# ALiBi attention stage of a macaron kernel: q and k features in another memory order, another queue order, value tiles among the projections, the last sums inverted whole

### Which function is being tuned?

```python
def _L0_attn_ref(x, w_qkv, b_qkv, w_out, b_out):
    qkv = jnp.einsum('bsd,od->bso', x, w_qkv) + b_qkv
    q, k, v = jnp.split(qkv, 3, axis=-1)
    ...
    scores = jnp.einsum('bqhd,bkhd->bhqk', q, k) * scale
    slopes = _alibi_slopes(H, ALIBI_BIAS_MAX)
    positions = jnp.arange(1 - S, 1, dtype=jnp.float32)
    alibi = slopes[:, None] * positions[None, :]
    scores = scores + alibi[None, :, None, :]
    scores = jnp.where(causal[None, None, :, :], scores, jnp.float32(-1000000000.0))
    attn = jax.nn.softmax(scores, axis=-1)
    out = jnp.einsum('bhqk,bkhd->bqhd', attn, v).reshape(B, S, D)
    return jnp.einsum('bsd,od->bso', out, w_out) + b_out
...
x = x + 0.5 * _L0_ffn_ref(_layernorm(x, axis=-1), ...)
x = x + _L0_attn_ref(_layernorm(x, axis=-1), ...)
x = x + 0.5 * _L0_ffn_ref(_layernorm(x, axis=-1), ...)
x = x + 0.5 * _L1_ffn_ref(_layernorm(x, axis=-1), ...)
x = x + _L1_attn_ref(_layernorm(x, axis=-1), ...)
x = x + 0.5 * _L1_ffn_ref(_layernorm(x, axis=-1), ...)
```

### What was edited?

Features of q and k come by feature first and head second within a tile of 128 (weights are loaded and rows written with that pattern; the bias is loaded as rows, reordered by GpSimd, transposed by TensorE). In the queue each period's fills and shift rows come first. Two value tiles stand between the two projections of batch row 1; the constants are made earlier. Of the 8 sets of sums the last two are read spread and inverted as 128 x 512 instead of 128 x 32, and set 6 is scaled in period 15. The output products of the first four tiles come before those of the others, and their residuals before the last scaling.

```diff
@@ -1159,9 +1159,17 @@
-SCALED_AT = {10: (0, 1), 12: (2, 3), 14: (4, 5)}
-INVERTED_AT = {9: (0, 1), 11: (2, 3), 13: (4, 5), 15: (6,)}
+SCALED_AT = {10: (0, 1), 12: (2, 3), 14: (4, 5), 15: (6,)}
+INVERTED_AT = {9: (0, 1), 11: (2, 3), 13: (4, 5)}
 READ_AT = {8: (0, 1), 10: (2, 3), 12: (4, 5), 14: (6,)}
+
+
+def inverted_whole(m):
+    return m >= MADE - 2
+
+
+def scaled_steps(n):
+    return (2, 3) if len(SCALED_AT[n]) == 2 else (4,)
@@ -1214,7 +1222,7 @@
         self.s_inv, self.s_inv_rows = sem("inv"), [sem(f"inv_rows{n}") for n in range(2)]
-        self.s_inv_in = [sem(f"inv_in{n}") for n in range(2)]
+        self.s_inv_in, self.s_inv_whole = [sem(f"inv_in{n}") for n in range(2)], sem("inv_whole")
         self.s_o, self.s_o_hi, self.s_o_lo = sem("o"), sem("o_hi"), sem("o_lo")
@@ -1245,6 +1253,7 @@
             slope_col = core.sbuf(f"{name}_slope_col", [H, 1], F32, early)
+            bias_rows = core.sbuf(f"{name}_bias_rows", [2 * KT, 2, P], F32, early)
             position = core.sbuf(f"{name}_position", [H, S], F32, early)
@@ -1253,6 +1262,7 @@
         s_spread = sem("spread")
+        s_bias_turn, s_bias_t, s_bias_columns = sem("bias_turn"), sem("bias_t"), sem("bias_columns")
         s_slope, s_slope_t, s_slope_col, s_position = sem("slope"), sem("slope_t"), sem("slope_col"), sem("position")
@@ -1286,7 +1296,8 @@
                     src = out_rows[:, r, :] if kind == "wo" else \
-                        w_qkv[("wq", "wk").index(kind) * D + r * P:("wq", "wk").index(kind) * D + (r + 1) * P, :]
+                        w_qkv[("wq", "wk").index(kind) * D + r * P:("wq", "wk").index(kind) * D + (r + 1) * P, :
+                              ].rearrange("(h c) k -> c h k", c=HD)
                     if at >= 2:
@@ -1299,7 +1310,8 @@
                     for at, part in enumerate((hi, lo, hi) if kind == "q" else (hi, hi, lo)):
-                        sp.dma_start(rows[:, at * HD:(at + 1) * HD, :], part).then_inc(qd.s_made_rows[kind], 16)
+                        sp.dma_start(rows[:, at * HD:(at + 1) * HD, :].rearrange("h c t -> c h t"),
+                                     part).then_inc(qd.s_made_rows[kind], 16)
@@ -1338,8 +1350,12 @@
                         sp.wait_ge(qd.s_o_lo, m - 1)
-                    sp.dma_start(qd.sums[:, m % 2, :], qd.raw_rows[r, :, HD, b, :].rearrange("h (a c) -> h a c", c=32)
-                                 ).then_inc(qd.s_sums_in[m % 2], 16)
+                    if inverted_whole(m):
+                        sp.dma_start(qd.inv[:, m % 2, :], qd.raw_rows[r, :, HD:HD + 1, b, :].broadcast_to([HEADS, HD, S])
+                                     ).then_inc(qd.s_inv_in[m % 2], 16)
+                    else:
+                        sp.dma_start(qd.sums[:, m % 2, :], qd.raw_rows[r, :, HD, b, :].rearrange("h (a c) -> h a c", c=32)
+                                     ).then_inc(qd.s_sums_in[m % 2], 16)
                     sp.dma_start(qd.o[:, m % 2, :], qd.raw_rows[r, :, 0:HD, b, :]).then_inc(qd.s_o_in[m % 2], 16)
@@ -1360,12 +1376,11 @@
+                sp.dma_start(bias_rows[:, 0, :], b_qkv[0:2 * D].rearrange("(r p) -> r p", p=P)).then_inc(qd.s_bias, 16)
                 stage(0)
...
                 sp.dma_start(wv_nat[:], w_qkv[2 * D:3 * D, :].rearrange("(r p) c -> p r c", p=P)).then_inc(s_wv, 16)
-                with nc.allow_non_contiguous_dma(reason="biases by column: a few KB"):
-                    sp.dma_start(qd.bias[:], b_qkv[0:2 * D].rearrange("(r p) -> p r", p=P)).then_inc(qd.s_bias, 16)
                 sp.dma_start(v_bias[:], spread(b_qkv[2 * D:3 * D])).then_inc(s_v_bias, 16)
@@ -1380,26 +1395,25 @@
                 for n in range(FIRST_PERIOD, QUADS):
+                    if n + 3 < QUADS:
+                        fill(n + 3)
+                    if 0 <= n + 1 < QUADS:
+                        shifts(n + 1)
                     if projection_at(n - 1) and n > FIRST_PERIOD:
                         write_made(projection_at(n - 1))
-                    if n + 3 < QUADS:
-                        fill(n + 3)
                     if 2 <= n <= min(SCALED_AT):
                         write_raw(n - 2)
-                    if 0 <= n + 1 < QUADS:
-                        shifts(n + 1)
                     if n in WEIGHTS_AT and STAGED.index(WEIGHTS_AT[n]) + 2 < len(STAGED):
                         stage(STAGED.index(WEIGHTS_AT[n]) + 2)
+                    if n in INVERTED_AT:
+                        inverses(*INVERTED_AT[n])
                     if n >= min(SCALED_AT):
                         write_raw(n - 1)
-                    if n in INVERTED_AT:
-                        inverses(*INVERTED_AT[n])
                     if n in READ_AT:
...
                 read_values(MADE - 1)
-                inverses(MADE - 1)
@@ -1428,6 +1442,9 @@
                     pool.memset(slope[:, h:h + 1], 2.0 ** (-8.0 * (h + 1) / H) / scale).then_inc(s_slope, 1)
+                pool.wait_ge(qd.s_bias, 16)
+                pool.tensor_copy(bias_rows[:, 1, :].rearrange("r (c h) -> r c h", c=HD),
+                                 bias_rows[:, 0, :].rearrange("r (h c) -> r c h", c=HD)).then_inc(s_bias_turn, 1)
                 blocks_pool(pool)
@@ -1458,7 +1475,7 @@
                         if use == ("q", 0):
-                            act.wait_ge(qd.s_bias, 16)
+                            act.wait_ge(s_bias_columns, 1)
                         if at >= 1:
@@ -1509,6 +1526,8 @@
                 norm_hi_act(act, norm, [2, 3])
+                act.wait_ge(s_bias_t, 1)
+                act.activation(qd.bias[:], core.bank(5)[:, 0:2 * KT], ACT.Copy).then_inc(s_bias_columns, 1)
                 split_hi(("wq", 0))
@@ -1532,8 +1551,8 @@
                             shift(n + 1)
-                        if step in (2, 3) and n in SCALED_AT:
-                            o_hi(SCALED_AT[n][step - 2])
+                        if n in SCALED_AT and step in scaled_steps(n):
+                            o_hi(SCALED_AT[n][scaled_steps(n).index(step)])
                         if step == 1 and n in WEIGHTS_AT:
@@ -1543,7 +1562,6 @@
                 raw(QUADS - 1)
-                o_hi(MADE - 2)
                 o_hi(MADE - 1)
@@ -1597,8 +1615,11 @@
                         dve.wait_ge(qd.s_dense, split_at(("k", MADE - 1)) + 1)
+                    dve.wait_ge(qd.s_inv_in[m % 2], 16 * (m // 2 + 1))
+                    if inverted_whole(m):
+                        dve.reciprocal(qd.inv[:, m % 2, :], qd.inv[:, m % 2, :]).then_inc(qd.s_inv_whole, 1)
+                        dve.wait_ge(qd.s_inv_whole, m - MADE + 3)
                     dve.wait_ge(qd.s_o_in[m % 2], 16 * (m // 2 + 1))
-                    dve.wait_ge(qd.s_inv_in[m % 2], 16 * (m // 2 + 1))
                     dve.tensor_tensor(qd.o[:, m % 2, :], qd.o[:, m % 2, :], qd.inv[:, m % 2, :], ALU.mult
@@ -1623,43 +1644,42 @@
                 split_lo(("k", 0))
-                norm_lo_dve(dve, norm, [6, 7])
-                for r in range(KT):
-                    split_lo(("wv", r))
                 dve.wait_ge(s_position, 1)
...
                                          ALU.mult, ALU.subtract).then_inc(qd.s_constant, 1)
+                norm_lo_dve(dve, norm, [6, 7])
+                for r in range(KT):
+                    split_lo(("wv", r))
                 split_lo(("q", 1))
-                split_lo(("k", 1))
-                split_lo(("wq", 1))
                 dve.wait_ge(s_v_bias, 16)
...
                     value_tile(t)
+                split_lo(("k", 1))
+                split_lo(("wq", 1))
                 dve.wait_ge(s_mask, 2)
...
                             tops(n + 2, step)
-                        if step in (2, 3) and n in INVERTED_AT and step - 2 < len(INVERTED_AT[n]):
+                        if step in (2, 3) and n in INVERTED_AT:
                             inverse(INVERTED_AT[n][step - 2])
-                        if step in (2, 3) and n in SCALED_AT:
-                            scale_values(SCALED_AT[n][step - 2])
-                            o_lo(SCALED_AT[n][step - 2])
+                        if n in SCALED_AT and step in scaled_steps(n):
+                            scale_values(SCALED_AT[n][scaled_steps(n).index(step)])
+                            o_lo(SCALED_AT[n][scaled_steps(n).index(step)])
                         if n in VALUES_AT and step in (0, 2, 4) and step // 2 < len(VALUES_AT[n]):
...
                             split_lo(projection_at(n))
-                scale_values(MADE - 2)
-                o_lo(MADE - 2)
-                inverse(MADE - 1)
+                dve.wait_ge(s_xb, NT)
+                for t in FIRST_HALF:
+                    residual(t)
                 scale_values(MADE - 1)
                 o_lo(MADE - 1)
-                dve.wait_ge(s_xb, NT)
-                for t in range(NT):
+                for t in SECOND_HALF:
                     residual(t)
@@ -1707,7 +1727,7 @@
                     if t == 0:
-                        pe.wait_ge(qd.s_dense_free, len(PROLOGUE))
```

(16 more changed lines are left out.)

### What does the profiler show before the change?

The page is one execution under the profiler, slowest core; times in us unless marked ns, Lnnn a source line. Parts: engine busy times, 40 slices in busy tenths (PEclk is TensorE's granted clock), DMA queues, the critical chain, the costliest instruction groups (busy, mean ns, idle before and its releaser), DMA issues. The chain is left out here.

```text
span 1694.5 us, 24973 instructions
## 1 busy us (share of the span) xinstructions
PE 1574.4 (93%) x8873; PEld 1279.8 (76%) x8873; DVE 941.7 (56%) x2455; ACT 649.7 (38%) x1296; POOL 292.5 (17%) x327
## 2 busy tenths in 40 slices
PE   6888887769896999999999999999999999999899
PEld 5665343348685888888888888888888888888687
DVE  6646566545535465565565565665655655655642
ACT  2234455522221344344344344343453443443231
POOL 3302332213203021021021020120120120210120
PEclk9998887788997999999999999999999999999989
DMA  3244545221202011011010110110110110100021
GB/s 94 64 132 126 172 133 182 85 63 20 82 0 75 13 50 38 13 50 37 12 50 20 30 50 12 37 50 7 42 50 0 50 38 11 50 12 1 1 81 50
DMA packets 80503, 88.20 MB, mean 52 GB/s; under 512 B 17520, under 2 KB 50544, under 8 KB 80448
## 3 DMA queue, kind: packets, MB, share of 16 engines
q1 hardware_dynamic: 80448, 87.49, 17.2%
HBM read 68.07 MB, written 19.27 MB: 52 GB/s over the span
## 5 line engine op out<-in xcount | busy, mean ns | idle before, releaser
L874 POOL TENSOR_TENSOR wide_wo_lo<-wide_stage_o,wide_wo_hi 128x1024 fp32r<-128x1024 f32 x16 | 38.4, 2402 | 736.4 <-ACT wide_wo_hi L870 736.4
L57 PE MATMUL psum<-wide_wv_hi,xt_hi 128*128 128x256 f32 x512 | 146.7, 287 | 0.6 <-DVE wide_v_lo L1006 0.6
L1580 DVE CUSTOM_DVE_ANT_0 alibi_scrap<-psum,alibi_mask 128x512 f32<-128x512 f32 (+3 forms) x256 | 111.5, 487 | 64.4 <-PE psum L1734 64.0
L58 PE MATMUL psum<-wide_wv_lo,xt_hi 128*128 128x256 f32 x512 | 143.5, 280 | 0.0
L59 PE MATMUL psum<-wide_wv_hi,xt_lo 128*128 128x256 f32 x512 | 143.4, 280 | 0.0
L713 ACT ACTIVATE wide_probs<-wide_probs,wide_shift 128x128 f32<-128x128 f32 (+3 forms) x256 | 140.8, 552 | 6.1 <-DVE wide_shift L704 6.1
L754 ACT ACTIVATE wide_pt_hi<-psum 128x1280 fp32r<-128x1280 f32 x64 | 79.4, 1240 | 149.4 <-PE psum L747 149.4
L999 DVE TENSOR_TENSOR x<-psum,x 128x512 f32<-128x512 f32 x128 | 88.1, 688 | 48.0 <-PE psum L59 44.6
L1493 ACT ACTIVATE alibi_probs<-psum 128x1024 f32<-128x1024 f32 (+1 forms) x96 | 84.7, 882 | 75.7 <-PE psum L1766 75.3
L700 DVE CUSTOM_DVE_ANT_0 wide_probs<-psum,wide_mask 128x128 f32<-128x128 f32 (+3 forms) x256 | 110.4, 487 | 0.0
L57 PE MATMUL psum<-wide_wo_hi,wide_o_hi 128*128 128x512 f32 x256 | 106.8, 417 | 1.6 <-DVE wide_o_lo L1006 1.5
(11 more groups left out here) (316 smaller groups left out, 4006.2 us busy)
## 6 DMA issues: line engine op xcount, KB each, us to landing
wide_stage_q<-L_attn_wq SPq DMA_DIRECT2D x32, 256.0 KB, 3.0
wide_stage_k<-L_attn_wkv SPq DMA_DIRECT2D x16, 512.0 KB, 3.9
wide_stage_v<-L_attn_wkv SPq DMA_DIRECT2D x16, 512.0 KB
wide_stage_o<-L_attn_wo SPq DMA_DIRECT2D x16, 512.0 KB
alibi_ka<-alibi_k_rows SPq DMA_DIRECT2D x32, 200.0 KB
alibi_qa<-alibi_q_rows SPq DMA_DIRECT2D x32, 192.0 KB
alibi_q_rows<-alibi_q_hi SPq DMA_DIRECT2D x16, 256.0 KB
alibi_k_rows<-alibi_k_hi SPq DMA_DIRECT2D x16, 256.0 KB
```

The costliest lines, as they stand in the source:

```text
L57: pe.matmul(out, w_hi, x_hi, start=first, stop=False)
L58: pe.matmul(out, w_hi, x_lo, start=False, stop=False)
L1580: dve.tensor_tensor_reduce(out=qd.scrap[:, topped[0] % 2, 0:keys], in0=qd.natural_bank(step, strip)[:, at:at + keys], in1=qd.mask[:, S - k ...
```

### What were the times without the change?

| | |
|---|---|
| median of 3 runs | 1702.0 us (1691.6 to 1703.61) |
| profiled execution | 1696.19 us, span 1694.5 us, mean granted clock 0.954 |
| TensorE busy, whole span | 1574.4 us (93%) |
| TensorE busy, 67 to 94 us (start of the stage) | 20.72 us, clock 0.87 |
| 94 to 104 us | 3.94 us, clock 0.67 |
| 104 to 137 us | 33.00 us, clock 1.00 |
| 137 to 338 us (quads) | 163.24 us, clock 0.84 |
| 338 to 376 us (end of the stage) | 25.88 us, clock 0.93 |

### What was expected?

The prediction took TensorE to set the attention stage's pace, idling only where a producer is late. Its terms, 7 + 16 + 5 + 6 = 34 us at best, were cut to 31: 1702 - 31 = 1671 us, range 1654 to 1689.

### Faster or slower?

The edit saved 2.5% of the run time.

The changed kernel takes 1658.4 us (median of 4 runs, 1654.05 to 1659.38) against 1701.0 us for the kernel before (median of 4, 1691.6 to 1703.61): a ratio of 0.9753, with a 95% interval of 0.9727 to 0.978. The profiled execution took 1657.53 us, span 1655.8 us, mean granted clock 0.962.

What follows compares the result with a forecast made beforehand.

Steps and rivals of the forecast that it cites:

- That the shift rows' waits would go: Quads: TensorE's 19.8 us of waits in six places shrink once feature writes queue behind the shift row; 16 us off.
- The step in between: Quads' queue: the shift row's transfer is issued two to three us earlier and queues behind half as many bytes.
- The new feature order: Risk in the quads: strided feature rows slow writes and fills, some 2 us in each of 16 quads; about 1720 us.
- The clock term: Quads: stalls are followed by matmuls of 0.79 instead of 0.50 us; fewer stalls may return another 5 us.
- The idle term: Quads: 16 us taken off TensorE's 19.8 us of waits for the shift row's transfer.
- The fear that waits would move to the exponentials: Attention stage: some waits will move to the exponentials, so 31 us is kept of 34 us at best.
- The start: Start of the attention stage: value tiles ahead of the k projection take off 6 us idle, 1 us slow restart.
- The end: End of the attention stage: about 5 us from residuals moved ahead, about 1 us from the chain of sums; 6 us.
- The term that was too large: End of the stage: four of VectorE's eight residuals run ahead of the chain of last sums, worth about 5 us.
- The shorter chain of sums: End of the stage: last sums lose a DRAM round trip but need a whole reciprocal; chain ends about 1 us earlier.
- The whole reciprocal: End of the stage: 3.3 us for 512 columns, estimated from 0.35 us for 32 and 0.18 us for 4.

### Why was the prediction right, and where its sum was off?

The prediction was 1671 us (1654 to 1689); measured were 1658.4 us. The direction and the range held, the gain was 42.6 us and not 31.

**The main cause of the gain** is that TensorE no longer stalls between quads for the shift rows, the small transfers (4 KB) that carry the score maxima into the operands. Before, it waited for them six times, 2.2 to 4.3 us each (19.8 us), and at or soon behind a stall the products ran at the lower clock (0.79 us instead of 0.50). The stretch of the quads fell from 206.0 to 175.7 us, 30.3 of the 41.7 us that the attention stage lost: 17.5 us less idle time and 12.8 us less busy time for the same 1148 instructions. With the old queue order and the old feature order both put back, and nothing else, the kernel took 1690.2 us against 1658.4, and six such waits were there again (19.4 us).

**That the shift rows' waits would go** was right. The prediction gave the credit to the queue order, and half of the reason was missing. With the old queue order alone put back the kernel lost 10.1 us, with the old feature order alone 6.9 us, with both 31.8 us. A shift row is late when it stands behind the feature writes and these are slow. Take it from behind them, or make them fast, and most of the stalls go or become short. The step in between was also sized too small: the row was to be sent two to three us earlier. Before each of the six stalls it had lain finished for 4.5 to 5.4 us, and in the changed kernel most rows are sent within 0.1 us.

**The new feature order** was only named as a risk, that strided rows might slow the transfers, and its gain was put at nothing. The writes got faster: while they alone moved, the 16 DMA engines were busy for 0.99 of the time and moved 337 GB/s, against 0.50 and 174 GB/s in the kernel before. The same memory order with each write cut into two of 8 features had 0.53 and 177 GB/s, and the old feature order put back into the changed kernel 0.54 and 184. So it is the slowest dimension of a write, 8 against 16, that counts, and not which rows lie together. The Trainium skill states a rule for this (DMA: Bandwidth & Descriptors, section Why a DMA increments its semaphore by 16 and not by 1, on how many engines): the largest number up to 16 that divides the slowest dimension of both sides, hence 8 engines for `h c t` and 16 for `c h t`. The trace does not list the engines of one copy, but the shares of 0.50 and 0.99 agree with it. In time, the halved writes cost 6.2 us and the old feature order 6.9 us; part of the 6.2 us can be the issue of the added writes, about 1.8 us a set.

**The clock term** was mis-sized: the prediction gave 5 us to fewer slow products, the quads' busy time fell by 12.8 us. Three profiles with the same quads have 155.0 to 157.9 us of busy time there, so the 12.8 us are 10 to 13. The slow products also do not begin with every stall, as the prediction read them: of the six stalls four are followed by a product of 0.79 or 0.80 us, two by one of 0.50. It matters how long a stall is, not only how many there are. With the old queue order and fast writes nine waits made 12.6 us, six of them at most 1.2 us with products of 0.50 us behind them, and the clock of the quads was 0.89, as in kernels without such waits; with six waits averaging 3.2 us it was 0.82. The Trainium skill (TensorE: Matmul & The Clock Gate, What's actually happening) states two clock levels, the lower one after idleness; the pair of product times, 0.79 and 0.50 us, and the lower one behind long stalls agree.

**The idle term** of 16 us was near: idle time in the quads fell by 17.5 us. The fear that waits would move to the exponentials hardly came true: those waits were 16.4 us before and 17.6 us after.

**The start**, predicted 7 us, fell by 6.9 us (37.2 to 30.3), but not by the new order alone, so the exact hit is partly luck. TensorE's idle time there was 8.5 us before, 5.4 us with the new order and slow writes, 6.3 us with the old order and fast writes, and 3.3 us with both. So the order is worth about 3 us of idle time and the faster writes 2; the remaining 1.7 us are faster products, and two profiles with the same start differ by as much (30.3 and 32.4 us). **The end**, predicted 6 us, fell by 4.5 us (33.1 to 28.6). The term that was too large is the one for moving four residuals ahead of the last scaling: 5 us predicted, 3.2 measured. The last four did not follow at once: they waited 1.1 us for TensorE and then took 6.3 us with their statistics, against 10.4 us for all eight before. The shorter chain of sums gave 1.3 us, predicted 1. The whole reciprocal took 3.35 us where 3.3 had been estimated from two narrow ones.

**What stays open**: the whole time with the old start alone (1659.6 us) and with the old order of residuals alone (1658.5 us) is within the scatter of the changed kernel's 1658.4 us, though the stretches show 4.8 and 3.2 us. Four runs of each do not separate 3 us from that, with an unchanged first stage of 71 to 78 us at clocks of 1.00 to 0.91. Together they do seem to show: with only the two old orders of the quads put back, the kernel was still 10.8 us faster than the one before, and these two stretches were 9.8 us shorter. Why neither shows alone was not isolated.

### What carries over to other kernels?

Look at the slowest dimension of a DMA's pattern, not only at its bytes: the same 256 KB went at twice the rate with 16 features outside than with 8 heads outside. A small transfer that TensorE waits for belongs ahead of the bulk in an in-order queue, and the effects of two remedies for one late transfer do not add up: test each alone and both undone. Count a stall of 2 us or more at more than its length, since products behind it may run at the lower clock; here about 12 us of slow products went with 17.5 us of idle time.

### What did the runs show that was not expected?

The unchanged first stage varies with the clock: 70.8 us at 1.00 in the profile before, 76.0 us at 0.93 in the changed kernel's, 78.0 us at 0.91 in the one with halved writes, with 284 or 285 TensorE instructions each time. So a change under about 4 us can be lost in medians of four runs, and in a stretch of the trace its idle time is firmer than its length. And the first product behind each of the six short stalls (0.55 to 1.18 us) still took 0.50 us. Behind the stalls of 1.9 us and more the clock was down at once (0.79 or 0.80 us for the product) or within 2 us: in the kernel before, one stall of 4.26 us was followed by a product of 0.50 us, and 0.7 us after that product's start by eight value products that took 1.91 us, where the same eight take 1.05 us behind the short stalls.
